# GpSimd's last eight scatters issued in two groups of four, each behind a wait for all scatters issued before

### What is the reference?

```python
def _L1_ffn_ref(x, Wr, br, W1, b1, W2, b2):
    xt = x.reshape(-1, d)                       # 8192 tokens of 128
    route_prob = jax.nn.softmax(xt.astype(jnp.float32) @ Wr + br, axis=-1)
    routes = jnp.argmax(route_prob, axis=-1)
    p_max = jnp.max(route_prob, axis=-1)

    def expert_step(acc, inp):
        w1, bb1, w2, bb2, e = inp
        h = jax.nn.gelu(xt @ w1 + bb1, approximate=False)
        y = h @ w2 + bb2
        return (acc + y * (routes == e)[:, None].astype(y.dtype), None)
    out, _ = jax.lax.scan(expert_step, jnp.zeros_like(xt), (W1, b1, W2, b2, jnp.arange(E)))
    out = out * (p_max / jax.lax.stop_gradient(p_max))[:, None]

x = _L0_conv_ref(x, ...)        # softmax attention, 8 heads of 16, and a residual
t = _to_tokens(x)
t = t + _L1_attn_ref(_ln_t(t), L1_attn_Wq, L1_attn_Wk, L1_attn_Wv)   # causal spiking attention
t = t + _L1_ffn_ref(_ln_t(t), L1_ffn_Wr, L1_ffn_br, L1_ffn_W1, L1_ffn_b1, L1_ffn_W2, L1_ffn_b2)
x = _from_tokens(t, x)
```

### What was edited?

Ahead of the first and of the fifth scatter of the last image GpSimd now waits until `s_sent` shows that all scatters issued up to there have landed: 56 for the first, 60 for the fifth. Nothing else is changed.

```diff
--- before.py
+++ after.py
@@ -1072,6 +1072,9 @@
         scatter(B - 2, 6)
         scatter(B - 2, 7)
         for k in range(KT):
+            if k % 4 == 0:
+
+                pool.wait_ge(s_sent, 16 * ((B - 1) * KT + k))
             scatter(B - 1, k)
 
     def tensor(pe):
```

### What does the profiler show before the change?

The page is one execution under the profiler, slowest core; times in us unless marked ns, Lnnn a source line. Parts: engine busy times, 40 slices in busy tenths (PEclk is TensorE's granted clock), DMA queues, the critical chain, the costliest instruction groups (busy, mean ns, idle before and its releaser), DMA issues. The chain is left out here.

```text
span 1177.2 us, 23767 instructions
## 1 busy us (share of the span) xinstructions
PE 1079.2 (92%) x8040; PEld 530.6 (45%) x8048; DVE 877.9 (75%) x2004; ACT 779.0 (66%) x1691; POOL 322.2 (27%) x379
## 2 busy tenths in 40 slices
PE   5999999999999999999999999999888872899994
PEld 2223333333333333333333333333566652899993
DVE  4889879888987987988898798890477764455545
ACT  2167877777777777777787777778566541455553
POOL 4131041022104104102210410017215566344450
PEclk7599999999999999999999999999999985899997
DMA  5519008305602800830560270000421111222229
GB/s 132 115 39 178 23 2 174 65 8 109 131 2 62 157 22 2 181 58 2 109 131 2 69 133 22 1 20 1 143 36 33 35 37 61 59 72 69 69 56 287
DMA packets 73244, 85.53 MB, mean 73 GB/s; under 512 B 15544, under 2 KB 57144, under 8 KB 71592
## 3 DMA queue, kind: packets, MB, share of 16 engines
q1 hardware_dynamic: 64712, 72.91, 28.9%
q0 software_dynamic: 4320, 8.89, 2.3%
q10 hardware_dynamic: 4096, 2.23, 0.8%
HBM read 57.08 MB, written 26.65 MB: 71 GB/s over the span
## 5 line engine op out<-in xcount | busy, mean ns | idle before, releaser
L733 DVE TENSOR_REDUCE neg_half<-slot 128x1 f32<-128x512 f32 x1024 | 634.5, 683 | 102.7 <-PE slot L508 85.3
L647 ACT ACTIVATE probs<-ring 128x512 f32<-128x512 f32 x1024 | 528.8, 602 | 137.0 <-PE ring L517 134.6
L517 PE MATMUL ring<-stack_q,stack_k 50*128 50x512 bf16 (+1 forms) x2048 | 420.9, 383 | 1.9
L559 PE MATMUL acc<-probs,v_sb 128*32 128x512 f32 x2048 | 273.6, 606 | 0.0
L517 PEld LDWEIGHTS ring<-stack_q,stack_k 50*128 50x128 bf16 (+1 forms) x2048 | 152.4, 93 | 257.9 <-issue 110.7
L510 PE MATMUL slot<-twin_k,twin_q 48*128 48x512 bf16 x512 | 183.5, 393 | 20.2 <-DMA twin_q<-parts_dram 12.2
L508 PE MATMUL slot<-stack_k,stack_q 48*128 48x512 bf16 x512 | 162.7, 393 | 2.8 <-DVE neg_half L733 2.8
L1573 ACT ACTIVATE zt<-bank,b_of 128x128 f32<-128x128 f32 x284 | 81.2, 369 | 78.3 <-PE bank L1541 78.3
L423 POOL CAST m_parts<-neg_max 128x16 bf16<-128x16 f32 x32 | 6.3, 196 | 380.0 <-DVE neg_max L739 380.0
L510 PEld LDWEIGHTS slot<-twin_k,twin_q 48*128 48x128 bf16 x512 | 47.7, 94 | 95.2 <-DVE neg_half L733 73.0
L1516 POOL DMA_INDIRECT rows_tok<-zt,x_in x71 | 68.1, 959 | 80.8 <-DVE zt L1601 78.6
(11 more groups left out here) (161 smaller groups left out, 1106.4 us busy)
## 6 DMA issues: line engine op xcount, KB each, us to landing
parts_dram<-parts SPq DMA_DIRECT2D x30, 384.0 KB, 5.7
stack_k<-parts_dram SPq DMA_DIRECT2D x16, 384.0 KB, 6.0
stack_q<-parts_dram SPq DMA_DIRECT2D x32, 192.0 KB, 7.3
x_in<-rows_in SPq DMA_DIRECT2D x71, 64.5 KB
xp<-in_x SPq DMA_DIRECT2D x8, 512.0 KB, 5.0
stack_k<-parts_dram SPq DMA_DIRECT2D x16, 256.0 KB, 3.6
xr<-in_x SPq DMA_DIRECT2D x8, 512.0 KB, 4.7
out<-zt SPq DMA_DIRECT2D x16, 256.0 KB, 2.1
```

Source lines behind the costliest of these rows:

```text
L517: return pe.matmul(out[:, :], stack_k[s % STACK_BUFS][rows, h, kt * P:(kt + 1) * P], stack_q[s % STACK_BUFS][rows, half, h, :], start=star ...
L559: mm = pe.matmul(acc[32 * h:32 * h + 32, :], v_sb[s // G % 2][:, kt, s % G * HG + h, :], probs[:, j % PROBS, h, :], start=(kt == 0), stop= ...
L647: act.activation(probs[:, j % PROBS, h, :], ring[n % S_BANKS][:, :], ACT.Exp).then_inc(s_empty[n % S_BANKS], 1)
L733: dve.tensor_reduce(neg_half[q % 2][:, half, k:k + 1], slot[n % M_BANKS][:, :], AX.X, ALU.max, negate=True).then_inc(m_empty[n % M_BANKS], 1)
```

### How fast was the old version?

| what | value |
|---|---|
| time, median of 3 runs | 1180.17 us (1179.7 to 1180.6) |
| the profiled execution's own time | 1179.38 us |
| its span in the trace | 1177.2 us |
| busy: PE, DVE, ACT, POOL | 92%, 75%, 66%, 27% |
| L1016 POOL indirect DMA rows_in | x64, 62.2 us busy, mean 972 ns |
| L1516 POOL indirect DMA rows_tok | x71, 68.1 us busy, mean 959 ns |
| granted clock of TensorE, 980 to 1000 us, 1000 to 1010 us, 1010 to 1146 us | 0.50, 0.52, 1.00 |

### Did it help?

The kernel needs nearly the same time, 0.28% more.

| | us, median | lowest to highest |
|---|---|---|
| before | 1180.31 | 1177.62 to 1185.44, 42 runs |
| with the change | 1183.16 | 1179.26 to 1189.88, 42 runs |

The two medians lie 2.85 us apart. The ratio of the comparison, which is not the quotient of the two medians, is 1.0028, 95% interval 1.0019 to 1.0036: 3.3 us longer (2.2 to 4.3). That is slower by more than 0.2%, though the low end of the interval lies just under it. The profiled execution took 1182.63 us (before 1179.38), its span is 1180.6 us (before 1177.2). Busy times have hardly moved (GpSimd 322.2 us in both, TensorE 1079.2 and 1080.0 us): the loss is waiting.

A forecast was written before the change was run, and what follows sets the result against it. GpSimd's scatters were taken to bound the kernel there: waits of 1.4 and 2.6 to 3.5 us, less 0 to 0.6 us at the last landing, sum to 3.4 to 4.9, likeliest 3.6: 1183.8 us, range 1182.3 to 1185.2.

The forecast's parts named there:

- the second wait: Ahead of the last image's fifth scatter: needs the fourth's landing, 3.6 to 4.5 us beside tail copies; costs 2.6 to 3.5 us.
- the point near the low end: Likeliest sum 3.6 us within 3.4 to 4.9, because four scatters in flight crowd the queue less than eight.
- The first wait: Ahead of the last image's first scatter: it starts at 989.9 instead of 988.48, 1.4 us late.
- The gain in the last landing: Last scatter may land in 2.4 to 3.0 us instead of 3.03, queue emptied and tail copies over: 0 to 0.6 us back.
- the delay reaches the end whole: All engines of the expert stage start from the last scatter's landing, so the 3.4 to 4.9 us should reach the end whole.
- The strongest way to the other side: Scatters in fours land in 2.4 us, the fifth's wait costs only 1.4: 2.2 us remain, 1182.4 us, no change (same: 0.13).

### Why was the prediction right?

The main cause of the measured outcome, 1180.31 to 1183.16 us (ratio 1.0028, 1.0019 to 1.0036): GpSimd's scatters stand on the path that sets the end, and each of the two added waits puts a full landing between two scatters that used to follow at 1.26 us. In the trace the waits cost 1.31 and 2.31 us of GpSimd's time, and the last scatter starts 3.6 us later, counted from the routing choice of the last image. Its landing fell from 3.03 to 2.33 us, so the loads of the expert stage start 2.9 us later by the same count.

The forecast was 3.6 us, taken from a sum of 3.4 to 4.9 us, with a range of 2.1 to 5.0. Measured are 2.9 us (medians) or 3.3 us (ratio). The mechanism was right; that the number came so near is in part luck. By the trace the sum should have been 3.6 - 0.7 = 2.9 us, below its own low end: the second wait was sized too large, and the point near the low end was chosen for a reason that did not hold, as told below. The range held because it also took in the other case that was weighed, in which the scatters land so fast that only 2.2 us remain.

- That the waits cost the time by what they wait for was right. With two idle waits, in the same places but on a semaphore reached 2 us before, the kernel took 1180.59 us against 1180.70, and the last scatter started 12.06 us after the routing choice as against 12.05. With the wait ahead of the first scatter alone that start came 1.38 us later, with the wait ahead of the fifth alone 2.06 us later; their sum is 3.44 us, where both together gave 3.61. The times of these two kernels, 0.18% (0.06 to 0.31) and 0.12% (-0.02 to 0.26) longer, agree with that but are too coarse to split the change; the split is read from the traces. With a wait ahead of each of the last eight scatters the time grew by 11.9 us.
- The first wait was forecast at 1.4 us (a landing of 2.4 us and 0.27 us until GpSimd goes on, less 1.26 us that pass anyway) and measured 1.31; the landing it waited for took 2.30 us. That is near the floor: with SyncE's tail copies moved behind the scatters, and no added waits, all of the last eight landed in 2.3 to 2.5 us. The Trainium skill, DMA: Bandwidth & Descriptors, section "Anatomy of one DMA — SWDGE (gpsimd) path", puts such a DMA's fixed cost at about 2.0 us, mostly the wait until the write is confirmed. The trace agrees in size (2.27 us from the start of the instruction for 128 rows of 516 bytes), but no run here shows how it divides.
- The second wait was sized too large: 2.6 to 3.5 us forecast, 2.31 measured. The fourth of the last eight scatters, for which it waits, landed in 3.30 us, and I had taken 3.6 to 4.5 us, the median and the longest of seven landings of the profile before, most of them beside the tail copies. The kernel with two idle waits, which has the old schedule, had none beyond 3.4 us, so 4.5 us is not what that schedule always gives. Of the 2.31 us, 1.3 are what any such wait costs and 1.0 comes from the tail copies: with the copies moved behind the scatters the second wait cost 1.27 us, and both waits together 2.60 us at the last landing (one execution each).
- The gain in the last landing was forecast at 0 to 0.6 us, partly because "four scatters in flight also crowd the queue less than eight". The size was near (0.7 us between the two profiles), that reason was wrong for the last landing. Eight were never in flight: at a step of 1.26 us and landings of 2.3 to 4.5 us there were two to four before, and up to three with the change. With the tail copies out of the way eight scatters at 1.26 us all landed in 2.3 to 2.5 us, and with the first wait alone, which empties nothing ahead of the last ones, the last landed in 2.40 us. What shortens the landing is that the last scatter starts after the tail copies. And part of the 0.7 us is chance: in the kernel with two idle waits the last scatter landed in 2.66 us, 14.72 us after the routing choice. With the change it landed 17.99 us after it, 3.3 us later than there. While the tail copies run, the pace of the scatters does count: with a wait ahead of each of the eight, four scatters beside the copies landed in 2.35 to 2.70 us.
- That the delay reaches the end whole was right: 3.0 us at the first load of the expert stage, 3.3 us at its last scatter, 3.4 us at the end of the span. Most of the 0.3 us added on the way comes at the stage's start: from its first matmul to its first scatter it took 8.26 us instead of 7.95, a time that varies by 1 us between executions of the old schedule (below). The strongest way to the other side, every landing at 2.4 us and so only 2.2 us lost, did not come: beside the tail copies the fourth scatter took 3.04 us with the second wait alone and 3.30 us with both.

Open: why one execution of the same schedule has landings up to 4.5 us beside the tail copies and another 3.4 us at most.

### What carries over to other kernels?

A wait for one's own last DMA costs its landing plus the time until the engine goes on, less the step to the next issue (here 2.30 + 0.27 - 1.26 = 1.31 us); where the issuing engine sets the end, each such wait is paid in full, so count the waits and read the landing beside the traffic of that very stretch. Eight small scatters in a row, two of them in flight at a time, landed as fast as one alone; what lengthened them was another queue's copies at the same time, and that less when they were sent one at a time. When a term comes from the landings of a single profile, widen it: another execution of the same schedule had 3.4 us where this one had 4.5.

### What did the runs show of the hardware that was not expected?

- Scatters from GpSimd and tail copies from SyncE slow each other, though the DMA engines are far from full (0.25 busy from 980 to 1000 us before). With the copies moved away 15 of 16 scatters landed in 2.3 to 2.5 us and one in 2.9; beside the copies, at a step of 1.26 us, the longest took 3.1 to 4.5 us, depending on the trace. A tail copy lands in 1.7 us alone and in a median of 1.9 to 3.0 us beside the scatters. The copies are not the only thing that lengthens a landing: earlier in the middle stage of the kernel before, with no tail copy under way, some scatters took up to 3.4 us (one of 899.94), and no run shows why. The Trainium skill, DMA: Bandwidth & Descriptors, section "Queues, rings and completion order", says that each DMA engine takes turns between the queues that have work for it, packet by packet. That fits copies of another queue lengthening a scatter, but no run here shows the turns.
- After a landing GpSimd went on 0.27 us later (989.63 to 989.90), SyncE 0.02 us later (1003.56 to 1003.58), both in the kernel with the change.
- TensorE's granted clock at the start of the expert stage does not follow the length of the idle time. All kernels begin it at 0.50, the 1.2 GHz level, and reach 1.00, the 2.4 GHz level, while its second or third tile runs. From the first matmul on x_in to the first scatter to `rows_tok` it took 7.95 us before, 8.26 us with the change, 8.24 us after 26.8 us of idle time (a wait ahead of each of the eight), 7.04 us after 30.2 us (the change, with the tail copies behind the scatters) and 6.93 us after 16.0 us in the kernel with two idle waits, whose clock rose earliest. The granted clock of the kernel before and then of the kernel with two idle waits (columns: stretch, its length, busy time and count of PE, PEld, DVE, ACT, POOL, then the clock, DMA share, GB/s), each with first matmuls at 1002.86 and 1001.60:

```profile
1008.00:1009.00 1.00, 1.00 (x7) 1.00 (x7) 0.19 (x1) 0.41 (x2) 0.00 (x0) 0.50 0.00 0
1009.00:1010.00 1.00, 1.00 (x8) 1.00 (x8) 0.10 (x1) 0.74 (x3) 0.00 (x0) 0.72 0.00 0
```

```profile
1005.00:1006.00 1.00, 0.74 (x3) 0.77 (x4) 0.16 (x2) 0.75 (x3) 0.00 (x0) 0.50 0.00 0
1006.00:1007.00 1.00, 1.00 (x11) 1.00 (x10) 0.55 (x3) 0.15 (x1) 0.00 (x0) 0.92 0.03 8
```

  This moves a single execution by about 1 us, a third of what the change costs, and may be one reason why the halves of the change can't be told apart by time.
